# Bringing the attention context to feature rows by transfers between partitions

**Trace summary.** How to read it: one execution, slowest core, us unless ns; L and a number is a source line. 1 busy time by engine, 2 the same in 40 slices (tenths; PEclk the granted TensorE clock), 3 DMA queues, 4 the chain that set the end, 5 groups by cost and what they waited for, 6 DMA issues and landing times. The chain is left out here.

```text
span 1912.2 us, 41418 instructions
## 1 busy us (share of the span) xinstructions
PE 1720.7 (90%) x15628; PEld 754.9 (39%) x15628; DVE 1501.3 (79%) x2306; ACT 1397.7 (73%) x2709; POOL 643.3 (34%) x1036
## 2 busy tenths in 40 slices
PE   3879999999999998998496799999999999998994
PEld 2322223223223235898273222232223223237894
DVE  4979999999999973544555999999999999935544
ACT  4479998998898986443234589988998998894441
POOL 4700033153243332575014600141333153243663
PEclk9889999999999999999696999999999999999997
DMA  3332232210010003675203200100100110024676
GB/s 118 129 135 77 84 116 96 99 44 20 22 43 27 15 18 122 199 247 167 88 1 99 86 22 20 37 22 20 37 28 21 34 47 20 5 88 134 217 244 200
DMA packets 93204, 155.15 MB, mean 81 GB/s; under 512 B 29712, under 2 KB 56848, under 8 KB 93008
## 3 DMA queue, kind: packets, MB, share of 16 engines
q1 hardware_dynamic: 83920, 133.78, 22.1%
q0 software_dynamic: 9088, 18.76, 2.8%
HBM read 93.93 MB, written 56.44 MB: 79 GB/s over the span
## 5 line engine op out<-in xcount | busy, mean ns | idle before, releaser
L1012 DVE TENSOR_REDUCE nmax<-ps 128x2 f32<-128x1024 f32 x1024 | 1180.9, 1215 | 91.5 <-PE ps L1578 89.1
L837 ACT ACTIVATE pbuf<-ps 128x512 f32<-128x512 f32 x2048 | 1106.4, 597 | 132.9 <-PE ps L1564 111.6
L1593 PE MATMUL ps<-pbuf,vst 128*32 128x256 f32 x8192 | 655.1, 392 | 19.8 <-ACT ct L814 19.8
L1578 PE MATMUL ps<-ks,qs 48*128 48x512 bf16 x2048 | 398.6, 387 | 28.6 <-DVE nmax L1012 19.6
L1564 PE MATMUL ps<-qs,ks 51*128 51x512 bf16 x2048 | 410.1, 389 | 12.7 <-DMA qs<-nm_scratch 12.1
L1593 PEld LDWEIGHTS ps<-pbuf,vst 128*32 128x32 f32 x8192 | 163.8, 108 | 398.7 <-issue 228.2
L1564 PEld LDWEIGHTS ps<-qs,ks 51*128 51x128 bf16 x2048 | 103.9, 93 | 422.1 <-ACT pbuf L837 354.2
L544 POOL CAST nm<-negm 128x16 bf16<-128x16 f32 x64 | 13.0, 203 | 718.5 <-DVE negm L1020 718.5
L886 ACT ACTIVATE mh<-ps,wt 128x256 f32<-128x256 f32 x312 | 126.1, 470 | 144.5 <-PE ps L1702 144.5
L674 POOL DMA_INDIRECT y_scratch<-ysb,goes x156 | 151.2, 969 | 86.0 <-DVE ysb L1365 50.7
L1702 PE MATMUL ps<-mx,wt 128*128 128x256 f32 x624 | 151.8, 387 | 3.1 <-DVE mx L1347 3.1
(11 more groups left out here) (236 smaller groups left out, 1225.6 us busy)
## 6 DMA issues: line engine op xcount, KB each, us to landing
wt<-in_w SPq DMA_DIRECT2D x78, 578.0 KB, 3.9
rows_scratch<-wt SPq DMA_DIRECT2D x52, 417.5 KB, 4.4
part_scratch<-qkv SPq DMA_DIRECT2D x32, 384.0 KB, 2.6
ks<-part_scratch SPq DMA_DIRECT2D x384, 32.0 KB
qs<-part_scratch SPq DMA_DIRECT2D x384, 32.0 KB
xt<-rows_scratch SPq DMA_DIRECT2D x78, 130.0 KB
qkv<-y_scratch SPq DMA_DIRECT2D x16, 512.0 KB, 7.1
y_scratch<-ysb,goes POOLq DMA_INDIRECT x156
```

Source lines behind the costliest of these rows:

```text
L837: act.activation(pbuf[:, step % 3, u, :], ps[:, s_bank(i), :], ACT.Exp, scale=SCALE).then_inc(s_taken, 1)
L1012: dve.tensor_reduce(nmax[:, half, kh, 4 * j + 2 * u:4 * j + 2 * u + 2], ps[:, bank:bank + 2, :], AX.X, ALU.max, negate=True).then_inc(max_ ...
L1578: last = mm(ps[:, bank + hb, :], qs[G % 3][rows, pair, first:first + P], ks[G % 3][rows, pair, kh * 512:kh * 512 + 512], start=True, stop= ...
L1593: last = mm(ps[32 * u:32 * u + 32, PV_BANK, cut], vst[G % 2][:, s % 8, u, :], pbuf[:, (G * 16 + s) % 3, u, cut], start=(s % 8 == 0 and par ...
```

**Timings so far.**

| stretch | us | TensorE busy | VectorE busy | ScalarE busy | GpSimd busy | granted clock | DMA share |
|---|---|---|---|---|---|---|---|
| whole span | 1912.2 | 1720.7 | 1501.3 | 1397.7 | 643.3 | | |
| 130 to 300: attention of layer 1, first sequence | 170.0 | 166.07 | 164.11 | 156.72 | 24.38 | 1.00 | 0.28 |
| 300 to 600: its further sequences | 300.0 | 291.53 | 288.44 | 269.78 | 98.99 | 1.00 | 0.15 |
| 600 to 720: its end | 120.0 | 116.12 | 100.74 | 107.65 | 40.22 | 1.00 | 0.08 |
| 720 to 860: experts | 140.0 | 130.57 | 62.57 | 68.08 | 73.29 | 0.98 | 0.59 |

**Task.**

```python
h = _layernorm(x, ln1_g, ln1_b)
q, k, v = ((h @ W).reshape(Bb, Ss, 16, 8) for W in (Wq, Wk, Wv))
attn = jax.nn.softmax(jnp.einsum('bqhd,bkhd->bhqk', q, k) / jnp.sqrt(8.0), axis=-1)
ctx = jnp.einsum('bhqk,bkhd->bqhd', attn, v).reshape(Bb, Ss, Dd)
x = x + ctx @ Wo
m = _layernorm(x, ln2_g, ln2_b)
# then each token's two best of eight experts (128 -> 512 -> 128, gelu), weighted, added to x
```

**Patch.** The values carry ones in eight columns, so each head's denominator stands on eight rows of ct. Eight transfers per half group move each head's features, and its denominators, from ct to feature rows of heads_in in SBUF. Per 512-token chunk VectorE takes one reciprocal (128x512) and GpSimd one product, and the product with Wo reads the result. The transposes of the context, its divisions on VectorE, the transposes back and their ScalarE copies are gone. Late jobs in the expert stage move by one tile from the second on.

```diff
@@ sync engine
+            def send_heads(layer, g, half):
+                b, gi = g // 4, g % 4
+                c = 2 * b + half
+                sp.wait_ge(ct_ready, 2 * (layer * GROUPS + g) + half + 1)
+                if c >= 4:
+                    sp.wait_ge(s_filled, S_SLOT[layer, "wo", c - 4] + 1)
+                for h in range(GH):
+                    to = slice(gi * 32 + h * DH, gi * 32 + (h + 1) * DH)
+                    for a in range(2):
+                        row = 32 * h + a * DH
+                        sp.dma_start(heads_in[to, c % 4, a, :], ct[row:row + DH, :]).then_inc(heads_landed[half], 16)
...
                     if g >= 0:
                         stack_max(layer, g, 1)
+                    if g >= 1:
+                        send_heads(layer, g - 1, 1)
...
                     if g + 1 < GROUPS:
                         stack_max(layer, g + 1, 0)
+                    if g >= 0:
+                        send_heads(layer, g, 0)
...
+                send_heads(layer, GROUPS - 1, 1)
@@ GpSimd: ones in eight columns beside the values, and the product
-                    last = pool.memset(vst[i][:, :, :, DH:DH + 1], 1.0)
+                    last = pool.memset(vst[i][:, :, :, DH:2 * DH], 1.0)
...
+            def share(layer, c):
+                n = layer * CHUNKS + c + 1
+                pool.wait_ge(heads_landed[c % 2], 16 * 4 * 2 * GH * (layer * BATCH + c // 2 + 1))
+                pool.wait_ge(share_ready, n)
+                pool.tensor_tensor(heads_in[:, c % 4, 0, :], heads_in[:, c % 4, 0, :], heads_in[:, c % 4, 1, :],
+                                   ALU.mult).then_inc(heads_ready, 1)
...
                     b, gi = mixed_batch(g), g % 4
+                    if b is not None and gi == 0:
+                        share(layer, 2 * b)
...
+                    if b is not None and gi == 0:
+                        share(layer, 2 * b + 1)
                     if b is not None and gi < 2:
                         norm2(layer, 2 * b + gi)
@@ ScalarE: the copy of the context waits until the half before has left
                 act.wait_ge(pv_done, 16 * G + 8 * half + 8)
+                if half:
+                    act.wait_ge(heads_landed[0], 16 * 2 * GH * (G + 1))
+                elif G:
+                    act.wait_ge(heads_landed[1], 16 * 2 * GH * G)
                 act.activation(ct[:, :], ps[:, PV_BANK, :], ACT.Copy).then_inc(ct_ready, 1)
@@ VectorE
-            def context(layer, g, half):
-                i = M_SLOT[layer, "ctx", g, half]
-                dve.wait_ge(max_filled, i + 1)
-                src = ps[:, m_bank(i), :].rearrange("p (t h n) -> p t h n", t=4, h=GH)
-                rd = rden[:, half, :].rearrange("p (t h) -> p t h", t=4)
-                chain.link(dve.reciprocal(rd, src[:, :, :, DH]))
...
-                dve.tensor_tensor(dst[:, :, g % 4 * 32:g % 4 * 32 + 32].rearrange("p t (h n) -> p t h n", h=GH),
-                                  src[:, :, :, 0:DH], rd.unsqueeze(3).broadcast_to([P, 4, GH, DH]),
-                                  ALU.mult).then_inc(max_taken, 1)
+            def shares(layer, c):
+                dve.wait_ge(heads_landed[c % 2], 16 * 4 * 2 * GH * (layer * BATCH + c // 2 + 1))
+                dve.reciprocal(heads_in[:, c % 4, 1, :], heads_in[:, c % 4, 1, :]).then_inc(share_ready, 1)
...
-                        if s == 4 and g >= 1:
-                            context(layer, g - 1, 1)
-                        if s == 12 and g >= 0:
-                            context(layer, g, 0)
+                        if s == 15 and g % 4 == 3 and g >= 0:
+                            shares(layer, g // 4 * 2)
+                        if s == 8 and g % 4 == 0 and g >= 4:
+                            shares(layer, g // 4 * 2 - 1)
@@ TensorE
-                elif what == "cx":
...
-                    turn4(bank, cx[:, c * 512:(c + 1) * 512]).then_inc(s_filled, 1)
                 elif what == "wo":
-                    pe.wait_ge(s_taken, S_SLOT[layer, "cx", job[1]] + 1)
+                    pe.wait_ge(heads_ready, layer * CHUNKS + job[1] + 1)
...
-            def turn_context(layer, g, half):
-                pe.wait_ge(ct_ready, 2 * (layer * GROUPS + g) + half + 1)
-                bank = m_slot(layer, "ctx", g, half)
-                turn4(bank, ct[:, :]).then_inc(max_filled, 1)
...
```

More of the change, by code:

```diff
@@ L98, in asides @@
     if b is not None and gi < 2:
-        put(0, "cx", 2 * b + gi)
         put(2, "wo", 2 * b + gi)
@@ L107, in asides @@
         put(1, "cnt")
-        put(14, "cx", CHUNKS - 2)
     if g == -1:
@@ L127 @@
 LAST = CHUNKS - 1
-LATE = (("wo", LAST - 1), ("cx", LAST), ("wo", LAST), ("zt", LAST - 1), ("lg", LAST - 1), ("zt", LAST),
-        ("lg", LAST), ("pre", BATCH - 1), ("cnt",))
-LATE_AT = {0: LATE[2:3], 1: LATE[3:4], 2: LATE[4:5], 3: LATE[5:6], 4: LATE[6:7], 7: LATE[7:9]}
+LATE = (("wo", LAST - 1), ("wo", LAST), ("zt", LAST - 1), ("lg", LAST - 1), ("zt", LAST), ("lg", LAST),
+        ("pre", BATCH - 1), ("cnt",))
+LATE_AT = {1: LATE[1:2], 2: LATE[2:3], 3: LATE[3:4], 4: LATE[4:5], 5: LATE[5:6], 8: LATE[6:8]}
 def late(layer, job):
@@ L162, in max_slots @@
                     order += [(layer, "m", g + 1, s, 0), (layer, "m", g + 1, s, 1)]
-                if s == 4 and g >= 1:
-                    order.append((layer, "ctx", g - 1, 1))
-                if s == 12 and g >= 0:
-                    order.append((layer, "ctx", g, 0))
-        order.append((layer, "ctx", GROUPS - 1, 1))
     return {key: i for i, key in enumerate(order)}
@@ L173 @@
 S_LAST = [S_SLOT[layer, "s", GROUPS - 1, 15, 3] + 1 for layer in range(2)]
-M_LAST = [M_SLOT[layer, "ctx", GROUPS - 1, 1] + 1 for layer in range(2)]
+M_LAST = [M_SLOT[layer, "m", GROUPS - 1, 15, 1] + 1 for layer in range(2)]
 def s_bank(i):
@@ L227, in macaron @@
         qkv = sb("qkv", [P, 3 * TILES * D])
-        cx = qkv[:, 0:TILES * D]
+        heads_in = qkv[:, 0:4096].rearrange("p (c a n) -> p c a n", c=4, a=2)
         small = sb("small", [P, sum(w for _, w in SMALL)])
@@ L245, in macaron @@
         wo_out, x2, x2b = (sb(n, [P, 512])[:, :] for n in ("wo_out", "x2", "x2b"))
-        cxt, mtf = ([sb(f"{n}{i}", [P, 512])[:, :] for i in range(2)] for n in ("cxt", "mtf"))
+        mtf = [sb(f"mtf{i}", [P, 512])[:, :] for i in range(2)]
         zn2 = sb("zn2", [P, 2, 2, KT, WIDE])
@@ L283, in macaron @@
             nmt = at_("nmt", [P, 2, P], BF16)
-            rden = at_("rden", [P, 2, 16])
         with ExitStack() as phase:
@@ L333, in macaron @@
         pv_done, ct_ready = sem("pv_done"), sem("ct_ready")
+        heads_landed = [sem(f"heads_landed{i}") for i in range(2)]
+        share_ready, heads_ready = sem("share_ready"), sem("heads_ready")
         split_done = [sem("k_split"), sem("q_split")]
@@ L659, in send @@
                 b = BATCH - 1
+                share(layer, LAST - 1)
                 root(layer, LAST - 1)
+                share(layer, LAST)
                 root(layer, LAST)
@@ L665, in send @@
                 for i in range(MOE_TILES):
-                    if i == 5:
+                    if i == 6:
                         add_before(layer, b)
-                    if i == 6:
+                    if i == 7:
                         pool.wait_ge(copied, 2 * (layer + 1))
@@ L774, in aside @@
                                    bank.rearrange("p (t n) -> p t n", t=4), ACT.Copy).then_inc(s_taken, 1)
-                elif what == "cx":
-                    act.activation(cxt[job[1] % 2], bank, ACT.Copy).then_inc(s_taken, 1)
                 elif what == "wo":
@@ L846, in late_aside @@
                 what = job[0]
-                if what == "cx":
-                    ins = act.activation(cxt[job[1] % 2], bank, ACT.Copy)
-                elif what == "zt":
+                if what == "zt":
                     ins = act.activation(mtf[job[1] % 2], bank, ACT.Identity, scale=cols[:, 2:3], bias=cols[:, 3:4])
@@ L874, in mix @@
             def mix(layer):
-                late_aside(layer, ("cx", LAST))
                 for i in range(MOE_TILES):
-                    if i == 6:
+                    if i == 7:
                         expo(layer, BATCH - 1)
@@ L891, in mix @@
                             late_aside(layer, job)
-                    if i in (1, 3):
+                    if i in (1, 4):
                         copy_rows(layer, LAST - 1 if i == 1 else LAST)
@@ L989, in project @@
                         parts(dve, chain, ct[:, :], a, c).then_inc(split_done[a], 1)
-            def context(layer, g, half):
-                i = M_SLOT[layer, "ctx", g, half]
-                dve.wait_ge(max_filled, i + 1)
-                src = ps[:, m_bank(i), :].rearrange("p (t h n) -> p t h n", t=4, h=GH)
-                rd = rden[:, half, :].rearrange("p (t h) -> p t h", t=4)
-                chain.link(dve.reciprocal(rd, src[:, :, :, DH]))
-                tile = (g // 4) * KT + 4 * half
-                dst = cx[:, tile * D:(tile + 4) * D].rearrange("p (t n) -> p t n", t=4)
```

(29 more changed lines are left out.)

**Estimate beforehand.** VectorE's running maxima, then TensorE's hold-ups reaching it, were taken to bound the steady groups. Attention's gains of 16 and 4 us against 8 us lost at its ends made -12 us: 1903 us, 1882 to 1927 us in 8 of 10 cases.

**Outcome.** Slower: a run takes 2.5% more time than it did.

The changed kernel took 1960.41 us (median of 4 runs, 1959.04 to 1961.83) against 1913.26 us: 1.0248 times the time before, 95% interval 1.0229 to 1.0267. It is slower by 47 us. The profiled execution's span is 1959.0 us against 1912.2 us, and the mean granted TensorE clock fell from 0.962 to 0.933.

The account below looks back on a forecast made before the run.

Parts of the forecast that it names:

- gain 16 us up to the last maximum: Attention beside the maxima: VectorE's own work rises by 10 us, 26 us of its idle comes back, about 16 us gained.
- What holds the steady groups: Steady attention groups: VectorE's running maxima hold the kernel, 276.0 us busy from 300 to 600 us, TensorE close behind.
- The reciprocal's length: VectorE's added 128x512 reciprocals: an estimated 3.5 us each, twelve of the 16 beside reduces, 41 us.
- The idle should mostly go, since TensorE regains slack: VectorE's idle before reduces in both layers' steady stretches, about 37 us: 26 us back.
- The idle's origin: Steady groups: the context's transposes on TensorE and its divisions on VectorE make much of the idle before the reduces.
- the prediction's removals: Beside reduces: 0.54 us of VectorE work per half group goes, 31 us, and 26 us of idle comes back.
- The last groups, which make no maxima, 4 us less: Attention's last groups, without maxima: a further gain of 4 us.
- The product begins about 4 us later, 8 us over two layers: Each attention's end: eight sends and first loads precede the first expert product, some 7 us instead of 2.8.
- The way to the other side: Strongest rival: long reciprocals stall TensorE through two maximum buffers, idle stays, late loads cost 8 us a layer; 1936 us; slower 0.22.

**Why the prediction was wrong.**

The prediction was 1903 us, faster; measured were 1960.41 us against 1913.26 us, a ratio of 1.0248. The main cause is two things that the change put on the path: a 3.35 us reciprocal on VectorE beside the running maxima, twelve times, and the sends of the last half ahead of the expert tiles' loads in the SP queue. With three tiles' loads put before those sends the changed kernel took 1938.15 us, with the twelve reciprocals beside maxima cut into four pieces each 1927.87 us, and with both 1904.44 us. In the traces the two layers' attentions, forecast to gain 16 us up to the last maximum, lost 17.5; the pauses before the expert stage, forecast 8 us longer, grew by 18.1; and the expert stage, left out of the sum, took 15.3 us more.

- **What holds the steady groups: right where no other job stands beside them.** The prediction held that VectorE's running maxima (its reduces of what TensorE writes to two buffers in turn) set the pace. From 136 to 245 us of the trace after, before any long reciprocal, VectorE is busy 108.26 of 108.50 us, and a half group (16 reduces and one minimum) takes 18.24 us instead of 18.93. The removal is worth what VectorE no longer does, 0.54 us, and a little more.

- **The reciprocal's length: right.** The estimate from two small ones was 3.5 us; 3.35 us were measured. The Trainium skill, page "VectorE: DVE Perf Modes", section on the fixed hardware budget, says that this operation is an iterated division in VectorE's pipe; the trace agrees in so far as a further column of it costs 6.3 ns (943 ns for 128 columns, 3351 ns for 512), where a reduce of 1024 columns takes 1216 ns in all.

- **"The idle should mostly go, since TensorE regains slack": this step failed.** It counted a reciprocal at its own length and took 26 us off for VectorE's idle time. But the two maximum buffers bridge far less than 3.35 us of VectorE: TensorE stopped for 2.77 to 3.06 us at each of the twelve holds (the times that a long reciprocal keeps VectorE from its reduces), its granted clock fell after them (0.52 and 0.51 over the some 6 us behind the first two), and VectorE then waited for TensorE in turn (2.79 us at one place). VectorE's idle before the reduces rose from 91.5 to 99.8 us over the span instead of falling; beside the reduces from each layer's 161st on, where the first hold falls, it rose from 41.8 to 54.6 us. With the reciprocals over 8 of 512 columns only, the two stretches of maxima became 59.1 us shorter, 4.9 us for each of the twelve (5.3 between the two runs that also had the loads ahead of the sends), where the work left out is 3.15 us. Cut into four pieces of 0.94 us, with 5 us more work on VectorE, TensorE waited for VectorE at most 0.66 us at a time around the pieces, the clock stayed at 1.00, and the stretches of maxima became 29.8 us shorter.

- **The idle's origin: also wrong.** Most of the idle before was not made by the context's transposes. In the sequences after the first, stops of 0.43, 1.11 and 1.05 us stand beside the jobs of the second norm and of the product with Wo, and they are there after the change too (0.47, 1.10, 1.05 us); of one group's stops only the one of 0.82 us went. Without the long reciprocals the two stretches of maxima are 19.1 and 22.5 us shorter than before, 41.6 us, where the prediction's removals (31 us of work and 26 us of idle) come to 57 us. The idle from each layer's 161st reduce on fell there from 41.8 to 32.2 us: some 10 us came back and not 26, and with the 31 us of work that makes the 41.6.

- **The last groups, which make no maxima, 4 us less: right.** From the last reduce to the last exponential the layers took 2.0 and 2.1 us less.

- **"The product begins about 4 us later, 8 us over two layers": mechanism right, size wrong.** The pause from the last exponential to the first expert product grew by 9.1 and 9.0 us. Eight sends take 5.41 us of the SP queue, 0.68 us each, and that the prediction had; it had too little for the loads behind them, which start about 1.1 us apart: the first rows were asked for at 752.56 us, and the product began at 756.77. With the loads ahead of the sends the pause was 3.8 us, 1.8 us less than before the change, which shows the order of the queue as the cause.

- **Left out of the sum: the expert stage itself.** It grew by 7.2 and 8.1 us. Its first eight products took 3.78 us instead of 1.99 at the low clock after a 10.45 us wait, and TensorE later waited 3.16 us for the last chunk's product, which stands behind its long reciprocal. With the loads ahead of the sends 4.4 and 5.6 us of it remained; with the reciprocals over 8 columns as well, nothing beyond 1.2 us.

- **The way to the other side was named, and its price was too low.** The prediction's strongest rival was just this, stops of TensorE through the two buffers, with the late loads at 8 us a layer: 1936 us. It reckoned the idle as staying, not as growing, and it had neither the clock nor the longer expert stage in it.

What stays open: how a hold's cost beyond its own work divides exactly into the stop and the low clock after it, since no long hold went without a slow stretch (two holds with half as much of it cost some 1.0 us less, so most of it is the clock); why a transfer within SBUF takes the SP queue twice as long as a stack load; why TensorE waits 1.3 to 2.3 us for the negated maxima's transfer at one place of the first layer, which it did not before the change; and how much a still finer cut, or another queue for the last sends, would bring, which was not tried.

**What to carry to other kernels.**

Where one engine feeds another through a pair of buffers and both are nearly full, price an instruction not by its sum alone but by its longest hold: compare it with what the buffers bridge, and add the slow stretch that can follow a stop of TensorE. Here the buffers bridged little (a hold of 3.35 us stopped TensorE for some 3 us, one of 0.94 us for 0.66 us), but after the short stops the clock stayed up. Merging many short divisions into few long ones can lose for that reason, and cutting the long one into pieces gives much of it back, even at more work in all: beside maxima a whole division cost 4.9 to 5.3 us and four pieces 2.4 to 2.6 us, each against one over 8 columns. And before sends are put at the end of a stage on a queue in order, see what the next stage wants from the same queue: here one line's place was worth 22 us.

**What the runs showed of the hardware.**

- A stop of TensorE of 2.77 us in otherwise full work was followed by about 6 us at half clock, in which the same products took 1.08 us instead of 0.64. Of the twelve stops of 2.77 to 3.06 us, ten were followed at once by a pair of maximum products at about half rate (0.60 to 0.61 us instead of 0.38 to 0.39) and had 6.8 us at half clock; two were not (0.39 us), and there half clock began some 1.5 us after the stop and lasted 3.4 us. With the reciprocals over 8 columns a stop of 2.31 us was followed by 3.4 us at half clock; with the loads moved as well, one of 2.14 us at the same place was not. Waits of 0.66 us left the clock at 1.00.
- A transfer of eight rows of 2 KB within SBUF takes 0.68 us of the SP queue (5.41 us for eight); the stack loads from DRAM, 32 KB each, take 0.34 us (3.04 us for nine), and the expert stage's loads start 1.1 us apart.
- The reciprocal costs 6.3 ns for each column beyond the start (943 ns for 128 columns, 3351 ns for 512).
